# Two rotary attentions of a decoder rewritten: scores with the keys on the partitions, softmax without a maximum, totals by a matrix of ones, one block for each attention

### What does this kernel compute?

```python
def qk_norm(x):
    return x * jax.lax.rsqrt(jnp.mean(x * x, axis=-1, keepdims=True) + EPS)

def sdpa(q, k, v, mask):
    scores = jnp.einsum('bhqd,bhkd->bhqk', q, k) / np.sqrt(HD).astype(np.float32)
    scores = jnp.where(mask, scores, jnp.float32(-1e+30))
    probs = jax.nn.softmax(scores, axis=-1)
    return jnp.einsum('bhqk,bhkd->bhqd', probs, v)

def local_gqa_attn(x, wq, wk, wv, wo):
    q = split_heads(x @ wq, H)
    k = split_heads(x @ wk, KVH)
    v = split_heads(x @ wv, KVH)
    q, k = (rope(q, BASE_L), rope(k, BASE_L))
    q, k = (qk_norm(q), qk_norm(k))
    k, v = (repeat_kv(k), repeat_kv(v))
    i = jnp.arange(x.shape[1])
    diff = i[:, None] - i[None, :]
    mask = (diff >= 0) & (diff < WIN)
    return merge_heads(sdpa(q, k, v, mask)) @ wo
```

### What does the change do?

Both attentions are written anew; the rest of the kernel is the same.

- Scores come out with the keys of two heads (an even and an odd one, 64 rows each) on the partitions, and 8 head pairs by 56 queries on the 448 columns: one matmul for each batch. GpSimd spreads the queries instead of the keys. The exponentials are then already laid out for the mixing, so the transposes of the probabilities and of the mix fall away.
- The maximum and its subtraction fall away. Totals are made by TensorE with a matrix of ones, 8 more matmuls of 56 columns for each batch; the reciprocal and the multiplication are done once for four batches.
- The turned queries and keys come from a second projection with swapped weight columns, not from a rotation matrix; squares are taken from the projections before the rotation.
- The rms norm is in the attention's own block, and one attention is one block. Weights and tables come in two transfers, with copies of key and value heads laid out by the host; most memsets fall away.
- The loop is written out over 32 batches, with three score banks, three spread buffers and four buffers of probabilities and values; the output projection of a chunk and its addition are done within the loop.

```diff
-                def turn(n, u):
-                    pe.wait_ge(s["exp_done"], n + 1)
-                    for j in range(HX // 2):
-                        mm = nc.tensor.transpose(ps[:, bank(u) + j // 4, P * (j % 4):P * (j % 4) + P],
-                                                 probs[u][:, 2 * j:2 * j + 2, :].rearrange("p h s -> p (h s)"), chip.ident[:])
-                    mm.then_inc(s["turned"], 1)
...
-                        step(nc.vector.scalar_tensor_tensor(probs_u, scores, SCALE, spread(mask[:], 1, HX), ALU.mult, ALU.add))
-                        step(nc.vector.tensor_reduce(top[u][:], probs_u, AX_X, ALU.max))
-                        nc.vector.tensor_tensor(probs_u, probs_u, spread(top[u][:], 2, S), ALU.subtract).then_inc(s["shifted"], 1)
...
+            def make(n):
+                c, queries = unit(n)
+                norm.wait_scaled(pe, c)
+                if latent and not queries:
+                    pe.wait_ge(s["latent_kept"], c + 1)
+                wait(pe, "roped", n - 1)
+                wait(pe, "squared", n - 1)
+                for k in range(2):
+                    if queries:
+                        weight, tokens = w[:, W_Q + k, :], normed[:, chunk[c], 0:S]
+                    else:
+                        weight, tokens = w[rows, W_K + k, :], source[rows, chunk[c], 0:S]
+                    nc.tensor.matmul(ps[:, 2 * (n % 2) + k, 0:CT], weight, tokens, start=True, stop=True).then_inc(s["made"], 1)
...
+            def scores(b):
+                pe.wait_ge(s["normed"], 3 * (b // CB) + 3)
+                pe.wait_ge(s["diag_ready"], b + 1)
+                if b == 0:
+                    pe.wait_ge(s["squared"], UNITS)
+                wait(pe, "masked", b - 2)
+                nc.tensor.matmul(ps[:, b % 3, 0:CT], k_parity[:, b].rearrange("p k s -> p (k s)"), diag[b % 3].rearrange("p j s -> p (j s)"),
+                                 start=True, stop=True).then_inc(s["scores_done"], 1)
+
+            def mix_values(b):
+                bank, first = 4 + b // QUAD % 2, S * (b % QUAD)
+                pe.wait_ge(s["exp_done"], b + 1)
+                pe.wait_ge(s["v_kept"], b + 1)
...
+                for stationary, column in ((None, first), (ones, QUAD * S + first)):
+                    for e in range(2):
+                        for i in range(HJ // 2):
+                            weight = values[b % QUAD][:, 2 * i + e, :] if stationary is None else stationary[:, e, :]
+                            mm = nc.tensor.matmul(ps[32 * i:32 * i + 32, bank, column:column + S], weight, probs[b % QUAD][:, 2 * i + e, :],
+                                                  start=(e == 0), stop=(e == 1))
+                mm.then_inc(s["mixed"], 1)
...
+            for t in range(B + 2):
+                if t < B:
+                    make_values(t)
+                    scores(t)
+                if t > 1:
+                    mix_values(t - 2)
+                if t % CB == 3 and t > CB:
+                    project((t - CB) // CB)
+            project(CH - 1)
...
+            for b in range(B):
+                keep_values(b)
+                exponentials(b)
...
+                nc.gpsimd.tensor_tensor(diag[b % 3][:], spread(qn[:, b, :], 1, HJ), spread(table["pair"], 2, S), ALU.mult).then_inc(s["diag_ready"], 1)
...
+            def rope(n):
+                dve.wait_ge(s["made"], 2 * n + 2)
+                wait(dve, "roped", n - 1)
+                nc.vector.tensor_tensor(norm.by_batch(sines[n % 2][:]), norm.by_batch(ps[:, 2 * (n % 2) + 1, 0:CT]), spread(table["sin"], 1, CB), ALU.mult).then_inc(s["turned"], 1)
+                dve.wait_ge(s["squared"], n + 1)
+                nc.vector.tensor_tensor(norm.by_batch(roped[n][:]), norm.by_batch(ps[:, 2 * (n % 2), 0:CT]), spread(table["cos"], 1, CB), ALU.mult).then_inc(s["turned"], 1)
+                dve.wait_ge(s["turned"], 2 * n + 2)
+                nc.vector.tensor_tensor(roped[n][:], roped[n][:], sines[n % 2][:], ALU.add).then_inc(s["roped"], 1)
...
+            def add_mask(b):
+
+                dve.wait_ge(s["scores_done"], b + 1)
+                wait(dve, "mixed", b - 3)
+                nc.vector.scalar_tensor_tensor(probs[b % QUAD][:], ps[:, b % 3, 0:CT].rearrange("p (j s) -> p j s", s=S), SCALE, spread(table["seen"], 1, HJ),
+                                               ALU.mult, ALU.add).then_inc(s["masked"], 1)
+
+            def scale_mix(g):
+                bank = 4 + g % 2
+                dve.wait_ge(s["mixed"], QUAD * g + QUAD)
+                nc.vector.reciprocal(inverse[:], ps[:, bank, QUAD * S:2 * QUAD * S]).then_inc(s["ratio"], 1)
+                dve.wait_ge(s["ratio"], g + 1)
+                nc.vector.tensor_tensor(mix[:, QUAD * g:QUAD * g + QUAD, :].rearrange("p b s -> p (b s)"), ps[:, bank, 0:QUAD * S], inverse[:],
+                                        ALU.mult).then_inc(s["scaled"], 1)
...
+    rotary_attention(chip, "g_", True, False)
+    rotary_attention(chip, "l_", False, True)
```

More of the change, by code:

```diff
@@ L2154, in _, with rotary_attention @@
                 nc.vector.tensor_tensor(goal, goal, ps[:, n, 0:CT].rearrange("p (n s) -> p n s", s=S), ALU.add).then_inc(s["added"], 1)
[L2157 to L2163, removed]
+ROTARY_TABLES = dict(cos=(0, S), sin=(S, 2 * S), seen=(2 * S, 3 * S), mean8=(3 * S, 3 * S + P), pair=(3 * S + P, 3 * S + P + HX // 2),
+                     parity=(3 * S + P + 8, 3 * S + P + 10), ones=(3 * S + P + 10, 3 * S + P + 74), norm=(3 * S + P + 74, 3 * S + P + 75))
+W_Q, W_Q_SWAPPED, W_K, W_K_SWAPPED, W_V, W_O, W_DOWN = 0, 1, 2, 3, 4, 6, 7
+def rotary_attention(chip, tag, latent, last):
+    nc, ps, xn, x = chip.nc, chip.ps, chip.xn, chip.x
+    LAT, HJ, QUAD = 32, HX // 2, 4
+    UNITS = 2 * CH
     SCALE = DX ** -0.5
-    sems = ("cleared landed spread latent_done latent_kept made kept rotated turned_cos roped squared power log root normed"
-            " pair_ready diag_ready scores_done shifted exp_done turned turned_kept v_done v_kept mixed scaled flipped flipped_kept"
-            " projected added chain")
+    sems = ("landed pads_clear latent_done latent_kept made squared power log root turned roped normed diag_ready v_done v_kept scores_done"
+            " masked exp_done mixed ratio scaled projected added")
     s = {k: chip.sem(tag + k) for k in sems.split()}
@@ L2171, in sbuf @@
             return own.enter_context(nc.sbuf_tensor(tag + name, shape, F32))
[L2172 to L2196, removed]
@@ L2197, in rotary_attention @@
-        n_loads = len(loads) + len(consts)
-        def unit(n):
[L2201 to L2284, removed]
-                    for odd in range(2):
[L2286 to L2294, removed]
-                        step(nc.vector.tensor_tensor(r3, r3, spread(cos[:], 1, CB), ALU.mult))
-                        nc.vector.tensor_tensor(r3, r3, w3, ALU.add).then_inc(s["roped"], 1)
-                    for n in units:
-                        c, queries = unit(n)
-                        r3, w3 = (v[n % 4].rearrange("p (b s) -> p b s", s=S) for v in (raw, work))
-                        dve.wait_ge(s["root"], n + 1)
-                        nc.vector.tensor_tensor((qn if queries else kn)[:, CB * c:CB * c + CB, 0:S], r3, w3, ALU.mult).then_inc(s["normed"], 1)
@@ new lines, in rotary_attention @@
+        table = {k: tables[:, a:b] for k, (a, b) in ROTARY_TABLES.items()}
+        ones = table["ones"].rearrange("p (e c) -> p e c", e=2)
+        normed, low = sbuf("normed", [P, B, SP]), sbuf("low", [LAT, B, SP])
+        norm_squares = [sbuf("norm_square%d" % c, [P, CT]) for c in range(CH)]
+        norm_roots = [sbuf("norm_root%d" % c, [P, CT]) for c in range(CH)]
+        roped, root = ([sbuf("%s%d" % (k, n), [P, CT]) for n in range(UNITS)] for k in ("roped", "root"))
+        sines = [sbuf("sines%d" % n, [P, CT]) for n in range(2)]
@@ new lines, in rotary_attention @@
+        qn, k_parity = sbuf("qn", [P, B, S]), sbuf("k_parity", [P, B, 2, SP])
+        diag = [sbuf("diag%d" % u, [P, HJ, S]) for u in range(3)]
+        probs = [sbuf("probs%d" % u, [P, HJ, S]) for u in range(QUAD)]
+        values = [sbuf("values%d" % u, [P, HJ, 32]) for u in range(QUAD)]
+        inverse, mix = sbuf("inverse", [P, QUAD * S]), sbuf("mix", [P, B, S])
+        norm = Norm(chip, xn, normed, False, [v[:] for v in norm_squares], [v[:] for v in norm_roots], (4, 5, 6, 7), table["norm"])
@@ new lines, in rotary_attention, with wait, _ @@
+        rows = slice(0, LAT) if latent else slice(0, P)
+        source = low if latent else normed
+        chunk = [slice(CB * c, CB * c + CB) for c in range(CH)]
+        block = own.enter_context(nc.Block(no_gpsimd_drain=True))
+        def unit(n):
+            return n // 2, n % 2 == 0
+        def wait(engine, name, value):
+            if value > 0:
+                engine.wait_ge(s[name], value)
+        @block.sync
+        def _(sp):
+            sp.dma_start(tables[:], chip.dram["L3_attn_%stables" % tag]).then_inc(s["landed"], 16)
```

(192 more changed lines are left out.)

150 lines of the change are left out of this document (1 added, 149 removed).

### What does the profiler show before the change?

How to read it: one execution, slowest core, us unless ns; L and a number is a source line. 1 busy time by engine, 2 the same in 40 slices (tenths; PEclk the granted TensorE clock), 3 DMA queues, 4 the chain that set the end, 5 groups by cost and what they waited for, 6 DMA issues and landing times. The chain is left out here.

```text
span 4559.1 us, 107054 instructions
## 1 busy us (share of the span) xinstructions
PE 3808.5 (84%) x44766; PEld 2654.6 (58%) x44766; DVE 2750.3 (60%) x4614; ACT 2185.3 (48%) x2885; POOL 1591.0 (35%) x1813
## 2 busy tenths in 40 slices
PE   6987549999996977799999969766679999995498
PEld 5865216777774446467777744333347777773366
DVE  5633458777773545487777734355668777773643
ACT  2234446666663233266666633343347666662010
POOL 0000026666660000266666600021446666640000
PEclk9989769999997999899999979887889999995698
DMA  3026025656551410265666511000045566540375
GB/s 136 0 80 249 3 61 149 151 147 154 151 136 33 108 46 0 63 152 146 148 153 150 138 36 52 25 4 4 0 113 148 147 151 148 146 105 1 103 190 139
DMA packets 205721, 463.42 MB, mean 102 GB/s; under 512 B 89518, under 2 KB 97198, under 8 KB 205006
## 3 DMA queue, kind: packets, MB, share of 16 engines
q1 hardware_dynamic: 203886, 457.20, 38.6%
q10 hardware_dynamic: 1440, 0.52, 0.1%
HBM read 212.85 MB, written 1.72 MB: 47 GB/s over the span
## 5 line engine op out<-in xcount | busy, mean ns | idle before, releaser
L1333 DVE TENSOR_REDUCE x_bank_top<-ps 112x1 f32<-112x500 f32 x2304 | 1419.8, 672 | 514.5 <-PE ps L1074 507.8
L1201 ACT ACTIVATE x_probs_t<-ps 128x1344 f32<-128x1344 f32 x768 | 991.8, 1291 | 211.7 <-PE ps L1091 207.2
L1091 PEld LDWEIGHTS ps<-x_queries,x_keys 128*128 128x128 bf16 x9216 | 488.2, 98 | 330.9 <-issue 150.9
L1074 PE MATMUL ps<-x_keys,x_queries 96*112 96x500 bf16 x2304 | 632.2, 380 | 5.9 <-DVE x_bank_top L1333 3.6
L1091 PE MATMUL ps<-x_queries,x_keys 128*128 128x112 bf16 x9216 | 584.7, 213 | 39.4 <-ACT x_probs_t L1201 36.6
L1104 PE MATMUL ps<-x_probs_t,x_values 128*32 128x112 f32 x18432 | 490.5, 263 | 5.5 <-ACT x_probs_t L1201 4.1
L1104 PEld LDWEIGHTS ps<-x_probs_t,x_values 128*32 128x32 f32 x18432 | 443.4, 111 | 70.2 <-issue 65.1
L1273 POOL TENSOR_TENSOR x_key_part<-x_key_whole,x_nothing 128x500 bf16<-128x500 f32 x279 | 348.7, 1250 | 273.1 <-ACT x_key_whole L1188 273.1
L1293 POOL MEMSET x_nothing<- 128x500 f32 x3 | 1.5, 515 | 1179.5 <-issue 1179.5
L1277 POOL TENSOR_TENSOR x_key_part<-x_key_left,x_nothing 128x500 bf16<-128x500 f32 x279 | 351.7, 1260 | 21.9
L1062 PE MATMUL ps<-x_wv,x_ctx_t 128*128 128x128 f32 (+1 forms) x2304 | 329.1, 286 | 2.7 <-ACT x_key_whole L1188 2.6
(11 more groups left out here) (474 smaller groups left out, 5225.5 us busy)
## 6 DMA issues: line engine op xcount, KB each, us to landing
x_keys<-x_key_part SPq DMA_DIRECT2D x1152, 192.0 KB, 3.7
x_ctx_t<-in_ctx_t SPq DMA_DIRECT2D x96, 750.0 KB, 5.9
cm_ctx_n<-in_ctx_n SPq DMA_DIRECT2D x32, 768.0 KB, 7.1
cm_ctx_t<-in_ctx_t SPq DMA_DIRECT2D x32, 750.0 KB, 8.9
e_share<-m_weight_scratch SPq DMA_DIRECT2D x32, 490.0 KB
e_spread_out<-m_slot_scratch SPq DMA_DIRECT2D x32, 490.0 KB
x_queries<-x_query_part SPq DMA_DIRECT2D x558, 28.0 KB, 2.6
e_share<-m_weight_rows SPq DMA_DIRECT2D x32, 448.0 KB, 5.8
```

The source lines that it names most:

```text
L1074: nc.tensor.matmul(ps[0:RW, n, 0:KB], queries[i // 2 % 2][0:TALL, p, i % 2, :], keys[i % 2][0:TALL, p, KB * n:KB * n + KB], start=True, st ...
L1091: mm = nc.tensor.matmul(ps[:, TURNED + c // VC, RW * (c % VC):RW * (c % VC) + RW], keys[i % 2][:, p, KT * c:KT * c + KT], queries[i // 2 % ...
L1201: nc.scalar.activation(probs_t[PROBS[p]].rearrange("k (n c) r -> k n (c r)", c=VC), ps[:, TURNED:TURNED + VR, 0:VC * RW], ACT.Exp, scale=s ...
L1333: nc.vector.tensor_reduce(bank_top[0:RW, p, n:n + 1], ps[0:RW, n, 0:KB], AX_X, ALU.max).then_inc(topped, 1)
```

### What were the times without the change?

| what | value |
|---|---|
| time, median of 3 runs | 4556.51 us (4545.63 to 4575.63) |
| profiled execution, its own time | 4560.83 us |
| profiled execution, span | 4559.1 us |
| rotary stage in the span | 2938.4 to 3344.1 us |
| loop over pairs, global and local | about 3012 to 3138 and 3210 to 3336 us |
| PE, DVE, ACT, POOL busy in the whole span | 84%, 60%, 48%, 35% |
| granted TensorE clock, mean | 0.918 |

### Did it help?

Run time went down by 3.8%.

| | before | after |
|---|---|---|
| time, median | 4563.21 us (4545.63 to 4575.63, 4 runs) | 4382.85 us (4380.13 to 4395.33, 4 runs) |
| ratio | | 0.9622, 95% interval 0.9597 to 0.9646 |
| span of the profiled execution | 4559.1 us | 4383.5 us |
| rotary stage in the span | 406.5 us | 226.8 us |

The kernel is 3.8% faster, 180 us by the medians. In the two profiled executions the stage is 406.5 - 226.8 = 179.7 us shorter and the whole span 175.6 us; the 4 us between them are within the spread of the runs, so the gain is the stage's.

A forecast was written before the change was run, and what follows sets the result against it. TensorE was taken to bound the new loops at 2.4 us a batch, 77 us a loop. Savings of 98 us (loops), 54 (preparations) and 4 (block ends) sum to 156 us: 4400 us, 4360 to 4450 in 8 cases of 10.

The forecast's parts named there:

- TensorE becomes the limit: New attention loops: TensorE's work sets 2.4 us a batch, 77 us a loop, with the other engines hidden.
- the old loop as one chain: Old loops: a pair goes back and forth between TensorE and VectorE, 7.9 us a step, 3.9 us a batch.
- 36 ns for each instruction of the short matmuls: New loop's mix: 16 short matmuls, 32 instructions at 36 ns each, 1.16 us a batch.
- the length of the loop beyond its batches: New loops: 2.4 us a batch with handovers and output projection, 77 us a loop; ends of blocks give some 4 us more.
- the preparations: Before both loops, with the norm: 45 and 41 us against 74 and 66, 54 us saved, VectorE's rotation setting them.
- The rival: New loops: TensorE granted half clock, 4.6 us a batch, 147 us a loop; 4600 us if preparation saves nothing; no separate chance.

### Why was the prediction right, and which of its steps were not?

**The main cause.** The rotary stage went from 406.5 to 226.8 us. Its two loops gave 108 us of this and its two preparations 72 us. In the old loop two legs of work stood side by side between one pair's scores and the next pair's: VectorE's mask, maximum and subtraction, and the transposes of the probabilities, their copy and the mix. With the maximum and subtraction alone left out of the old loop the kernel was 38 us faster, with the transposes and their copy alone left out it was 27 us slower, and with both left out 111 us faster (one run), as much as the two loops gave. In the new loop both legs are short, and TensorE mixes each batch two batches late and so waits for neither: 1.85 us a batch in the steady part, at a granted clock of 1.00, against 126 / 32 = 3.9 us at a granted clock of 0.84 before. This order is part of the cause: with each batch's mix put back behind its own scores the new kernel took 136 us more (one run).

**Right: TensorE becomes the limit, with 4400 us forecast and 4382.85 measured.** The forecast summed TensorE's work for a batch and took the other engines as hidden. In the trace after, TensorE is busy for all of 57.0 us between 2994 and 3051 us, and VectorE for 32 us of it. That the number came out within 17 us is partly luck, as the steps below show: a batch was taken too long, and the rest of the loop too short.

**Right in what mattered, wrong in its picture: the old loop as one chain.** The forecast listed VectorE's passes, exponential, transposes, copy and mix as one road that a pair goes back and forth on. They are two legs side by side, which meet at the scaling of the mix. On one road either cut would have paid; the one paid 38 us, and the other cost 27. The forecast's number didn't hang on this, as it was summed from the new loop's own work.

**Wrong step: 36 ns for each instruction of the short matmuls.** It was read from the old mix, whose weights have 64 columns. The new ones have 32, and cost 17 ns: 0.54 us a batch, not 1.16. The other two terms of a batch came near: 0.95 us for the scores against 0.79 forecast, and 0.36 us for the values against 0.35. Together these are 1.85 us, where the forecast, with handovers and the output projection, had 2.4. With 64 columns for half of them, those cost 38 ns and a batch 2.26 us in place of 1.85; another order of the same matmuls changed a batch by 0.04 us. The Trainium skill's page "TensorE: Matmul & The Clock Gate", section "LDWEIGHTS (loading the stationary operand)", says that a weight load's time goes with its columns and not with the length of the sum. This case's runs agree in the columns: in one run, at full clock, instructions with 64 and 32 columns took 38 and 21 ns, their weight loads 34 and 16 ns. Sums of different length were not compared.

**Wrong step: the length of the loop beyond its batches.** The forecast gave 77 us to a loop's 32 batches, and its sum leaves about 5 us for a loop's end; 74.9 and 75.8 us were measured for both together. The batches at their steady pace are 32 x 1.85 = 59 us, so the rest is 16 us and not 5: about 7 for a slow start, 5.5 for the end and 3 for three output projections between the batches. The start is slow for two reasons. VectorE norms all eight units of queries and keys before its first mask, so scores that were done at 2983.5 us were masked from 2990.1 us on; and after a wait of 4.78 us ahead of these scores TensorE ran at a granted clock of 0.50 up to 2997 us, with scores of 1.86 us in place of 1.02. Two errors of 18 and 11 us went against each other in each loop, and that they did is luck.

**Undersized: the preparations.** The forecast had them save 54 us; they saved 71.6. The forecast put the new ones at 45 and 41 us; they take 41.6 and 34.5 us up to the first scores. The old ones took 77.7 and 70.0 us to that point, and the forecast had counted 74 and 66, leaving out the first spread of keys on GpSimd. In the global one TensorE's first projection came 30.8 us after the stage's start before, and 10.6 us after. Before, the weights were only sent for behind VectorE's clearing of its buffers, and VectorE then stood 6.1 us for them; now two transfers start with the block and land under the norm. The rest, 46.9 against 31.0 us, is the rotation without its phases. The preparations' share was read from the two traces and not tried by itself.

**The rival: half clock in the new loop, 4.6 us a batch.** It did not come beyond the start, and from there to the loop's end the new order leaves TensorE no gaps. The rival is real, though: with each batch's mix put back behind its own scores, the same work took 4.71 us a batch at a granted clock of 0.50 in the whole global loop, and the kernel 4518.68 us. The local loop of that run reached full clock after its first batches and took 3.24 us a batch, so the lower clock is no necessary price of the gaps; it was one run, and how often either pace comes is not known. How much of the gain a mix one batch late would keep was not tried.

### What carries over to other kernels?

Before pricing a removal in a pipelined loop, draw the circle that closes a step and look for a second leg that ends in the same place; a leg as long as the one removed keeps nearly all the time. Give the matmul engine's order enough distance between making and using an intermediate, as a wait of 1.3 us a batch was paid as idle time here, and in one of two loops about once more as a lower clock. Price short matmuls from rows whose weights have the same number of columns.

### What did the runs show of the hardware?

- Less work can be slower. Without its transposes the old loop had TensorE busy 86 us of 137 where it had been 91 of 126; the granted clock went from 0.84 to 0.67, the 16 scores of the global loop from 36 to 50 us, and the kernel lost 27 us.
- The same loop held at either clock level: with the mix in its own batch's step the global loop stayed at half clock (1.2 GHz, 0.50) for all of 150 us although TensorE was busy 110 us of them, and the local one, with nearly the same work, went over to full clock (2.4 GHz, 1.00 from 3240 to 3290 us) after some batches and took 3.24 us a batch, not 4.71.
- The old subtraction took 1.95 to 2.20 us in the 13 steps of the global loop where GpSimd spread keys at the same time, and 1.09 us in the three where it did not. The Trainium skill's "GPSIMD Engine Reference", section "Specifications", says that GpSimd shares its memory interfaces with VectorE and gets into the way of VectorE's instructions with two SBUF inputs; the subtraction is one of these, and the trace agrees. In 12 of the 13 steps, all that show the end of GpSimd's work, the subtraction ended 0.94 or 0.95 us behind that end, as if it had stood until GpSimd was done. The mask, which reads PSUM and one SBUF tile, and the maximum with its one input kept their 1.09 us beside the same work. So a part of VectorE's leg in the old loop was GpSimd's.
- A reciprocal of 224 columns takes VectorE 1.56 us, the multiplication of as many columns 0.39 us. It is done once for four batches and stays hidden.
